# Loading the weight tiles of the first half ahead of twelve x tiles in the head of an eight-core transformer layer

### What is the reference?

```python
xn = layernorm(x)                       # x: 8 x 2048 x 2048, one sequence a core
h = layernorm(xn) * ln1_w + ln1_b
u = h @ in_w + in_b                     # 2048 x 2048: the product that the change touches
y = ssm_heads(u, A, Bm, Cm, Dm)         # 16 heads, a scan over the tokens
x1 = xn + y @ out_w + out_b
x1 = x1 + gelu(layernorm(x1) @ w1 + b1) @ w2 + b2
moe = sum_e combine_e * (xn @ Wa[e] @ Wb[e])   # top 2 of 8 experts, routed by xn
out = x + x1 + moe
```

### Which lines change?

The load order of the head becomes x tiles 0 to 3, in_w tiles 0 to 7, x tiles 4 to 15, in_w tile 8. Raw in_w tiles 2 and 3 go to x's first place in pool2 (two half places), once x tile 0 is normalized, so that in_w tile 4 waits for the reads of tile 0, tile 5 for those of tile 1, and tile 6 and later for those of the tile two before. x tile 4, which takes x's first place again, waits for the reads of in_w tiles 2 and 3. As `head_order` is computed from the load order, the order of the steps on each engine follows.

```diff
     loads = [("xload", t) for t in range(4)]
-    for k in range(8):
-        loads += [("wload", k), ("xload", k + 4)]
-    return loads + [("xload", t) for t in range(12, NT)] + [("wload", 8)]
+    loads += [("wload", k) for k in range(8)]
+    return loads + [("xload", t) for t in range(4, NT)] + [("wload", 8)]
+
+
+def raw_load(m):
+
+    return (f"wld{m}", 16) if 2 <= m < 4 else (f"wld{m % 2}", 16 * max(1, m // 2))
+
+
+def raw_freed_by(m):
+
+    return {2: None, 3: None, 4: 0, 5: 1}.get(m, m - 2)
...
     def rawsl(m):
+        if 2 <= m < 4:
+            return pool2[:, (m - 2) * 2048:(m - 1) * 2048]
         c = 16384 + (m % 2) * 2048 if m % 2 == 0 or m < 8 else 8448
...
     def sync(e):
...
                 landed(e, st)
+                if t == 4:
+                    e.wait_ge(s["v_pr"], 4)
+                    e.wait_ge(s["p_pre"], 4)
...
     def gpsimd(e):
...
-                if m >= 2:
-                    e.wait_ge(s["v_pr"], m - 1)
-                    e.wait_ge(s["p_pre"], m - 1)
+                if m in (2, 3):
+                    e.wait_ge(s["v_st"], 5)
+                    e.wait_ge(s["a_norm"], 1)
+                elif m >= 4:
+                    e.wait_ge(s["v_pr"], raw_freed_by(m) + 1)
+                    e.wait_ge(s["p_pre"], raw_freed_by(m) + 1)
```

More of the change, by code:

```diff
@@ L91, in head_order @@
     for m in range(9):
-        if m >= 2:
-            dep[("wload", m)] += [("prep", m - 2), ("pre", m - 2)]
+        if m in (2, 3):
+            dep[("wload", m)].append(("norm", 0))
+        elif m >= 4:
+            dep[("wload", m)] += [("prep", raw_freed_by(m)), ("pre", raw_freed_by(m))]
         add(("prep", m), "v", 1.3, [("wload", m)] + ([("unit", m - 8, 3)] if m >= 8 else []))
@@ L630, in landed @@
             else:
-                e.wait_ge(s[f"wld{i % 2}"], 16 * (i // 2 + 1))
+                sem, n = raw_load(i)
+                e.wait_ge(s[sem], n)
     def sync(e):
@@ L750, in gpsimd @@
                 m = st[1]
-                if m >= 2:
-                    e.wait_ge(s["v_pr"], m - 1)
-                    e.wait_ge(s["p_pre"], m - 1)
+                if m in (2, 3):
+                    e.wait_ge(s["v_st"], 5)
+                    e.wait_ge(s["a_norm"], 1)
+                elif m >= 4:
+                    e.wait_ge(s["v_pr"], raw_freed_by(m) + 1)
+                    e.wait_ge(s["p_pre"], raw_freed_by(m) + 1)
                 landed(e, st)
                 e.dma_start(out=rawsl(m), in_=d_inw[m].rearrange("p k j -> p (k j)")).then_inc(
-                    s[f"wld{m % 2}"], 16)
+                    s[raw_load(m)[0]], 16)
         def load_wa(n):
@@ L840, in pre @@
         def pre(m):
-            e.wait_ge(s[f"wld{m % 2}"], 16 * (m // 2 + 1))
+            sem, n = raw_load(m)
+            e.wait_ge(s[sem], n)
             if m >= 9:
```

### Where does the old version spend its time?

One profiled execution on the slowest core, in us unless ns is written; L12 is line 12 of the kernel. 1 busy time (PEld: TensorE's weight loads), 2 busy tenths in 40 slices (PEclk: granted clock), 3 DMA queues, 4 the chain that ended last, 5 costly groups with the idle time before them and its releaser, 6 DMA issues.

```text
span 2427.1 us, 35174 instructions; the slowest of 8 cores (2419.8 to 2427.1 us)
## 1 busy us (share of the span) xinstructions
PE 2378.2 (98%) x12280; PEld 1120.4 (46%) x12280; DVE 1315.7 (54%) x2097; ACT 550.0 (23%) x783; POOL 199.0 (8%) x344
## 2 busy tenths in 40 slices
PE   5999999999999999999999999999999999999998
PEld 3545555544444444444444444444444444444444
DVE  6503333426558845655655555575665555565566
ACT  4523332201114232023013013103202302301300
POOL 0000000000000100000000010000000000010100
PEclk9999999999999999999999999999999999999999
DMA  8602224352223644544444544769964544444488
GB/s 222 150 6 47 32 38 79 76 142 44 35 44 73 152 99 87 89 88 88 89 88 86 90 87 88 160 145 196 189 135 87 87 87 87 87 87 87 87 183 217
DMA packets 118618, 245.19 MB, mean 101 GB/s; under 512 B 12841, under 2 KB 55849, under 8 KB 115890
## 3 DMA queue, kind: packets, MB, share of 16 engines
q0 software_dynamic: 61472, 162.59, 39.4%
q1 hardware_dynamic: 56978, 80.35, 11.2%
HBM read 376.07 MB, written 29.40 MB: 167 GB/s over the span
## 4 chain that ended last, share of the span: by engine, by line
PE 95%; DMA 3%; issue 1%; DVE 1%; ACT 0%; DVEq 0%; POOL 0%; SPq 0%; ACTq 0%; POOLq 0%
PE pt_a L1196 50%; PE pt_b L1196 13%; PE pt_a L899 5%; PE pt_a L1060 5%; PE pt_b L1060 5%; PE pt_b L1029 5%; PE pt_b L1044 4%; PE pt_a L1083 2%; PE pt_b L1083 2%; PE pt_a L1015 1%; DMA pool<-x 1%; DMA bufA<-w_p 1%; PE pt_b L976 1%; PE pt_b L1123 1%; DMA pool<-wb_p 1%
## 5 line engine op out<-in xcount | busy, mean ns | idle before, releaser
L1496 DVE TENSOR_TENSOR bufA<-pt_a,bufA 128x512 bf16<-128x512 f32 (+1 forms) x480 | 331.9, 692 | 438.7 <-PE pt_a L1196 435.7
L1196 PE MATMUL pt_a<-bufB,pool 128*128 128x512 bf16 x2248 | 507.2, 379 | 0.1
L1196 PE MATMUL pt_a<-pool 128*128 128x512 bf16 x1536 | 347.7, 379 | 0.6 <-DVE bufA L1496 0.6
L1196 PEld LDWEIGHTS pt_a<-bufB,pool 128*128 128x128 bf16 x2248 | 219.4, 98 | 262.8 <-issue 0.5
L1686 ACT ACTIVATE bufA<-pt_a 128x512 f32<-128x512 f32 x160 | 95.6, 597 | 820.1 <-PE pt_a L1196 820.1
L1196 PE MATMUL pt_a<-bufB,bufA 128*128 128x512 bf16 x1080 | 245.7, 379 | 0.0
L1196 PEld LDWEIGHTS pt_a<-pool 128*128 128x128 bf16 x1536 | 149.5, 98 | 178.1 <-issue 1.1
L1689 ACT ACTIVATE pool<-bufA,b_c 128x512 bf16<-128x512 f32 x192 | 138.8, 723 | 310.7 <-DVE bufA L1496 310.6
L1496 DVE TENSOR_TENSOR bufA<-pt_b,bufA 128x512 bf16<-128x512 f32 (+1 forms) x160 | 110.7, 692 | 149.3 <-PE pt_b L1196 149.0
L1196 PE MATMUL pt_a<-pool,bufA 128*128 128x512 bf16 x768 | 173.6, 379 | 0.0
L825 POOL DMA_DIRECT2D pool<-w_p x168 | 90.1, 540 | 931.1 <-PE pt_a L1196 925.5
(11 more groups left out here) (198 smaller groups left out, 2380.3 us busy)
## 6 DMA issues: line engine op xcount, KB each, us to landing
pool<-w_p POOLq DMA_DIRECT2D x172, 512.0 KB, 7.4
bufA<-w_p POOLq DMA_DIRECT2D x84, 512.0 KB, 7.5
pool<-x SPq DMA_DIRECT2D x16, 1024.0 KB, 9.0
pool<-in_w_p POOLq DMA_DIRECT2D x16, 512.0 KB, 7.9
pool<-out_w_p POOLq DMA_DIRECT2D x16, 512.0 KB, 5.3
bufA<-x SPq DMA_DIRECT2D x32, 256.0 KB, 5.6
out<-bufA SPq DMA_DIRECT2D x32, 256.0 KB, 4.9
bufB<-x SPq DMA_DIRECT2D x32, 256.0 KB, 11.7
```

The source lines that it names most:

```text
L1196: i = e.matmul(bank(u, x), wblk(u, b)[:, k * 128:(k + 1) * 128], X_(name, k) if up else H_(name, k), start=(k == 0 and j in (0, 1, 3)), st ...
L1496: e.tensor_tensor(out, bank(u, x), other, ALU.add).then_inc(s["v_rd"], 1)
```

### What were the times without the change?

| | before |
|---|---|
| time, median of 3 runs | 2429.59 us (2429.53 to 2692.43) |
| profiled execution: its own time, span | 2428.67 us, 2427.1 us |
| PE busy, share of the span | 2378.2 us, 98% |
| DVE busy | 1315.7 us, 54% |
| ACT busy | 550.0 us, 23% |
| share of PE in the chain that ended last | 95% |
| granted clock, core 4 (the slowest) | 0.999 |
| PE busy in 0 to 20 us, 20 to 40, 40 to 60, 60 to 80 | 2.93, 11.61, 17.97, 18.20 us |
| PE busy in 80 to 100 us, 100 to 120 | 20.00, 19.00 us |

### What was predicted before the run?

The prediction took TensorE to bound the end through its idle time in the head: about 3 us idle and 1 to 3 us for successive transposes against 4.8 us saved, about zero, giving 2430.5 us, range 2425 to 2439.

### What happened to the run time?

Change in run time: +0.46%.

| | before | after |
|---|---|---|
| runs compared | 2429.53, 2429.59, 2431.25 us | 2439.39, 2442.84 us |
| ratio of these runs, 95% interval | | 1.0046 [1.0030, 1.0062] |
| profiled execution: its own time, span | 2428.67, 2427.1 us | 2442.84, 2441.3 us |
| median span of the eight cores, profiled execution | 2424.5 us | 2435.4 us |
| start of the first unit, median of the cores | 33.9 us | 34.3 us |

The change makes the kernel slower by 0.46%, about 11 us. The ratio, here and in the experiments, takes only executions in which all cores ran alike: in some executions one die or both show a lower clock and a longer time, as in two of the four after (their plain median is 2477.14 us) and in the profile of one experiment, which is read on its other four cores.

What follows compares the result with a forecast made beforehand.

Steps and rivals of the forecast that it cites:

- the end hangs on TensorE in the head: Head: 95% of the chain is PE, so a microsecond of PE idle won or lost moves the end about that much.
- The first unit was expected at about 36 us again: Head start: bound by loads; the fourth x tile and third in_w load hold the same places in the new order.
- The first group was expected to keep TensorE busy to 71 us: Eight units of 3.61 us, each with a 0.54 us bias product, the slow first one 6.25, from 36 us.
- the 8 us from issue to landing: Loads of in_w tiles 6 and 7, behind reads of tiles 4 and 5: tile 7 there at about 60 us.
- The step that failed: Between the groups: second group ready near 77 us, transposes fill PE to about 74, so about 3 us idle.
- The 9.0 us: First x tile's time from landing to router product (8.2 to 17.24 us), applied to x tile 7 landing near 68.
- the 4.8 us of idle before: PE idle from 40 to 120 us, mostly units waiting for weight preparation: all that weights in hand could win back.
- the sum: Head: about 3 us idle plus some 1 to 3 us for successive transposes, against 4.8 us saved: about zero, slightly loss.
- a less likely case: Between the groups: x tiles 4 to 7 so late that PE starves over 10 us and its clock falls, 2442 us.
- raw in_w tiles 6 and 7 wait for reads behind units: Head loads: these tiles wait for reads of tiles 4 and 5 behind units; x tiles 5 to 7 wait behind them.

### Why was the prediction wrong?

The kernel became 0.46% slower (ratio 1.0046, interval 1.0030 to 1.0062), about 2441 us; forecast were 2430.5 us and a range of 2425 to 2439. The main cause is the load order itself: with twelve x tiles behind all eight in_w tiles, the eight units of the first group run alone while VectorE and ScalarE have little to do, and then nothing is left to run between the transposes of x tiles 4 to 7. TensorE's idle time from its first unit to the last transpose of x rose from 4.8 to 11.9 us (medians of the cores), and its clock fell besides. With only four in_w tiles ahead and the other four in turn with x tiles, the raw places left as changed, the kernel took 1.0008 times the time before (0.9997 to 1.0018): most of the loss came back, about three quarters by the median span of all cores (2427.4 us, against 2425.1 before and 2433.8 with the change).

- That the end hangs on TensorE in the head was right. The last transpose of x came 10.4 us later, the last unit 10.4 us later, and the median core's span was 10.9 us longer.
- The first unit was expected at about 36 us again. It began at 34.3 us, against 33.9 before (medians). Right: it did not move by more than 0.4 us.
- The first group was expected to keep TensorE busy to 71 us, in_w tile 7 to be there at 60 us and x tile 7 near 68 us. In the trace these are 68.4, 56.3 and 69.7 us (slowest core). Near enough, though the 8 us from issue to landing that tile 7 was given stood below the median of 9.9 us of the loads before; it took 7.0.
- The step that failed is the one from there to the second group: 9.0 us from landing to the router product, so ready near 77 us, with about 3 us of idle. It began at 82.4 us, and TensorE stood 7.35 us in front of it; x tile 7 took 12.2 us from landing to its router product (69.7 to 81.9 us). The 9.0 us were those of the very first tile, which had the engines to itself. x tiles 4 to 7 came in a row: their statistics began at 57.6, 61.4, 67.1 and 69.9 us, each with a normalization of 2.1 us and evictions of 0.7 and 1.0 us behind it, in an order that each engine keeps. x tile 4 landed at 48.1 us and waited 9.5 us for VectorE, which stood in front of the preparation of in_w tile 7 and was idle for 3.45 us of that time, until that in_w tile landed. The Trainium skill, page "PSUM — Partial Sum Buffer", section "Engine vs sequencer instructions", says that the queues of ScalarE and VectorE are strictly first in, first out; this trace agrees, with those 9.5 us.
- The idle of one stretch is not the whole loss, and the 4.8 us of idle before were booked as saved in full, while the change won only 1.4 us between 40 and 60 us. A second stop was not in the sum: at 107.4 us TensorE waited 2.0 us for the normalization of a later x tile, and the stretch from 100 to 120 us lost 2.0 us of busy time against before.
- The lower clock was put at nothing in the sum and named only in a less likely case: x tiles so late that TensorE starves for over 10 us, at 2442 us. The measured 2441 us lie close to that figure, but by luck: TensorE stood 7.35 us, not over 10, and x tile 7 came only 1.7 us later than expected. What that case had right is that the clock falls with the stop. Behind the stop of 69 to 82 us the granted clock of the stretches from 60 and from 80 us was 0.84 and 0.81, that is, a mixture of 2.4 and 1.2 GHz; transposes took 1.86 us instead of 1.05 and a unit 6.07 us instead of 3.6. With extra matmuls in the stops the granted clock was 1.00 there, the unit took 3.61 us, and the last unit came 3.4 us earlier although the second group started no earlier. The Trainium skill, page "TensorE: Matmul & The Clock Gate", Part 1, section "Wait — 56ns, not 53.3ns?", has a 512-column matmul start every 215.7 ns at the full clock and every 426.7 ns at the lower one; sixteen would be 3.45 and 6.83 us, an estimate from these figures. The trace agrees with both: in the unit of 6.07 us the starts are 426 to 427 ns apart at first and 215 to 217 ns at its end, so it changed level in its course.
- That raw in_w tiles 6 and 7 wait for reads behind units was seen, and it is a part of the loss: with these two tiles in a place free at 30 us, they were issued at 37 and 41 us instead of 45 and 49, and the ratio fell from 1.0046 to 1.0026.

The parts overlap and don't add up: the clock falls because TensorE stops, and a shorter stop takes both with it. Two attempts to keep the load order and mend the engines' orders instead did not pay. Rewritten orders together with the early places for in_w tiles 6 and 7 brought the second group to 75.9 us (one core), but the next stop took the gain (1.0020); rewritten without these places, they gave 2444.0 and 2451.1 us. A better hand-made order is not excluded. Open too is what holds the last 2.3 us (median of all cores) that the half-way load order has over the kernel before; the ratio's interval reaches below 1 and doesn't show them. How much of its gain comes from the loads and how much from the engine orders that follow from them was not separated by a run of its own. That the loads of x are not all of it shows in two kernels whose x tiles 4 to 7 landed about equally early (medians 47.1 to 64.8 us and 50.0 to 62.2 us): with half of in_w ahead the kernel took 2431.2 us, with all of it ahead and tiles 6 and 7 in the early place 2435.8.

Was there anything to win? The kernel before had 4.8 us of idle there, and weights in hand won 1.4 us of busy time between 40 and 60 us; the three stretches behind lost 8.6 us (slowest core after against slowest core before).

### What carries over to other kernels?

Where the engine that bounds the time has a stock of independent work, that work is worth most when it lies between the steps of a latency-bound chain; a load order that lets it all run first leaves the chain bare. When a group of tiles must be complete before the next work, price the chain for the whole group in a row with each engine's order, not with the latency of one tile that had the engines to itself. Add the lower clock behind any stop of TensorE of some microseconds: here it was some 3 us on top of 7.

### What did the runs show of the hardware beside that?

The clock followed short stops. In the changed kernel waits of 3.52 and 1.87 us, with one router product between them, stood in front of a transpose that already ran at the lower level (1.86 us). With half of in_w ahead shorter waits did it: 1.50, 1.44 and 0.94 us within 7 us stood in front of a unit of 5.80 us, with a granted clock of 0.65 from 79 to 85 us. With a little over 6 us of useless matmuls in the stops of the changed kernel the remaining waits there, the longest 1.6 us, left the clock at 1.00, and these matmuls did not lengthen the stop.
